# LayerNorm statistics by bn_stats, and a reordered final normalization stage

**Trace summary.** One profiled execution on the slowest core, in us unless ns is written; L12 is line 12 of the kernel. 1 busy time (PEld: TensorE's weight loads), 2 busy tenths in 40 slices (PEclk: granted clock), 3 DMA queues, 4 the chain that ended last, 5 costly groups with the idle time before them and its releaser, 6 DMA issues.

```text
span 2209.5 us, 20687 instructions; the slowest of 8 cores (2193.0 to 2209.5 us)
## 1 busy us (share of the span) xinstructions
PE 1803.2 (82%) x8489; PEld 838.6 (38%) x8489; DVE 249.8 (11%) x448; ACT 640.5 (29%) x645; POOL 151.3 (7%) x231
## 2 busy tenths in 40 slices
PE   2249958888811199999999999999997969889695
PEld 2224434334310144444444444444443424334242
DVE  3520000000046500000000000000000010100101
ACT  3461166655555411111111111111113212222120
POOL 2200030000000000000000000000000010000101
PEclk8559958988855599999999999999998989989898
DMA  8600050000033222222222222222213131221301
GB/s 252 208 1 1 1 153 1 1 1 1 0 133 114 77 95 77 77 77 77 77 77 77 77 77 77 77 77 76 77 58 98 38 99 39 72 68 39 99 24 57
DMA packets 42370, 154.67 MB, mean 70 GB/s; under 512 B 6181, under 2 KB 6182, under 8 KB 36902
## 3 DMA queue, kind: packets, MB, share of 16 engines
q0 software_dynamic: 23984, 84.00, 11.6%
q1 hardware_dynamic: 18294, 69.35, 10.0%
HBM read 103.10 MB, written 16.78 MB: 54 GB/s over the span
## 4 chain that ended last, share of the span: by engine, by line
PE 75%; ACT 7%; DVE 6%; DMA 6%; issue 4%; POOL 1%; SPq 0%; DVEq 0%; ACTq 0%; POOLq 0%
PE PS L931 20%; PE PS L946 19%; PE PS L1071 19%; PE PS L487 5%; PE PS L581 3%; DMA out<-arena 3%; PE PS L596 2%; DMA arena<-patT 1%; ACT arena L625 1%; PE PS L645 1%; DVE arena L333 1%; PE PS L618 1%; PE PS L612 1%; DVE arena L786 1%; DVE arena L795 1%
## 5 line engine op out<-in xcount | busy, mean ns | idle before, releaser
L1071 PE MATMUL PS<-arena 128*128 128x512 bf16 x1956 | 451.4, 386 | 62.3 <-DVE arena L1010 51.4
L931 PE MATMUL PS<-arena 128*128 128x512 bf16 x2048 | 455.2, 381 | 5.4 <-DMA arena<-wu 5.4
L946 PE MATMUL PS<-arena 128*128 128x512 bf16 x1984 | 438.7, 379 | 0.0
L1071 PEld LDWEIGHTS PS<-arena 128*128 128x128 bf16 x1956 | 193.2, 99 | 305.3 <-issue 82.4
L931 PEld LDWEIGHTS PS<-arena 128*128 128x128 bf16 x2048 | 200.9, 98 | 249.0 <-issue 9.1
L955 ACT ACTIVATE arena<-PS,sgc_s 128x1024 bf16<-128x1024 f32 x64 | 71.2, 1113 | 735.6 <-PE PS L940 735.6
L946 PEld LDWEIGHTS PS<-arena 128*128 128x128 bf16 x1984 | 194.2, 98 | 234.1
L1038 ACT ACTIVATE arena<-arena 128x2048 bf16<-128x2048 int8 x64 | 121.7, 1908 | 358.7 <-PE PS L1060 348.7
L625 ACT ACTIVATE arena<-PS 128x1024 bf16<-128x1024 f32 x128 | 129.2, 1024 | 59.5 <-PE PS L612 59.5
L963 DVE TENSOR_TENSOR arena<-arena 128x1024 bf16<-128x1024 bf16 x64 | 44.3, 692 | 851.4 <-ACT arena L958 851.4
L870 PE MATMUL PS<-ident_s,arena 128*128 128x128 bf16 x120 | 14.1, 308 | 135.8 <-ACT arena L852 86.4
(11 more groups left out here) (118 smaller groups left out, 977.6 us busy)
## 6 DMA issues: line engine op xcount, KB each, us to landing
arena<-wg POOLq DMA_DIRECT2D x64, 512.0 KB, 3.5
arena<-wu POOLq DMA_DIRECT2D x64, 512.0 KB, 4.2
arena<-win SPq DMA_DIRECT2D x16, 1024.0 KB, 7.2
arena<-x SPq DMA_DIRECT2D x16, 1024.0 KB, 7.0
arena<-wd SPq DMA_DIRECT2D x64, 256.0 KB, 2.6
arena<-patT SPq DMA_DIRECT2D x16, 512.0 KB, 4.2
x1sp<-arena SPq DMA_DIRECT2D x8, 1024.0 KB, 4.7
arena<-x1sp POOLq DMA_DIRECT2D x32, 256.0 KB, 5.8
```

The lines of the kernel that those rows point to most:

```text
L931: En.matmul(PG[:, half * 512:half * 512 + 512], wgb[:, hc * 128:(hc + 1) * 128], x1nT3[:, hc, half * 512:half * 512 + 512], start=(hc == 0 ...
L946: En.matmul(PU2[:, half * 512:half * 512 + 512], wub[:, hc * 128:(hc + 1) * 128], x1nT3[:, hc, half * 512:half * 512 + 512], start=(hc == ...
L1071: En.matmul(PS[:, j * 512:(j + 1) * 512], fuse3[:, ic, j * 128:(j + 1) * 128], wdb[:, c * 512:(c + 1) * 512], start=(ic == 0), stop=(ic == ...
```

**Old kernel.**

- two timed runs: 2206.55 and 2468.48 us, median 2337.52
- profiled execution: its own time, its span: 2211.0 us, 2209.5 us
- spans of the 8 cores: 2193.0 to 2209.5 us
- TensorE, VectorE, ScalarE, GpSimd busy: 82%, 11%, 29%, 7%
- stage B, first activity to last eviction: about 5 to 147.6 us
- stage G, first load issued to last eviction: 619.2 to 771.2 us
- stage G, VectorE scaling of heads (L709, L715): 281 ns each, 12 to a tile
- stage G, ScalarE scaling of heads (L729, L735): 386 ns each, 4 to a tile
- stage G, VectorE eviction of a transposed tile (L880): 1225 ns each
- stage B, VectorE row sum of a tile (L365): 2276 ns each
- stage B, ScalarE square of a tile (L355): 1898 ns each
- stage B, interval between tiles on the chain (L388 at 92.87 and 108.35 us): 15.5 us

**Computes.**

```python
def layernorm(x):  # eps 1e-5, no weights
    m = mean(x); v = var(x)
    return (x - m) / sqrt(v + eps)

def attn(xn):      # 16 heads of 128, 1024 stored patterns for each head
    q = ((rms_norm(xn) * norm_query_w) @ W_in.T).reshape(B, S, H, D) @ W_q.T
    k = stored_patterns @ W_k.T;  v = stored_patterns @ W_v.T
    probs = softmax(einsum('bshd,hmd->bhsm', q * sigmoid(beta), k))
    a = einsum('bshm,hmd->bshd', probs, v).flatten()
    return rms_norm(a) * norm_retrieved_w + xn

def ffn(xn):       # int8 weights, 2048 -> 8192 -> 2048
    return ((silu((xn @ w_gate) * s_gate) * ((xn @ w_up) * s_up)) @ w_down) * s_down

x = x + attn(layernorm(x))
x = x + ffn(layernorm(x))
```

**Modification.** In stage B the square on ScalarE (with its accumulated sum) and the row sum on VectorE are replaced by four `bn_stats` of 512 columns and one `bn_aggr` on VectorE; the small products behind the square roots move from ScalarE to VectorE. In stage G the same is done for the second LayerNorm; the residual add is split in halves between VectorE and GpSimd; the RMS product has two buffers; and the order in which the helpers are emitted is new, with one iteration less in the pipeline.

```diff
 # stage B
-  Rs: activation(xsq, xt, Square, accum_out=wrk[W+1])          # B_S1
-  Rv: reduce_sum, tensor_scalar (mean), tensor_scalar, tensor_mul, tensor_sub,
-      tensor_scalar, tensor_scalar, reciprocal, reciprocal      # B_V1
+  Rv: bn_stats x4 (512 columns each), bn_aggr,
+      tensor_scalar, tensor_scalar, reciprocal, reciprocal      # B_V1
-  Rs: sqrt, sqrt, mul, mul, add, mul, mul, then the tile        # B_S2
+  Rs: sqrt, sqrt                                                # B_S2
+  Rv: scalar_tensor_tensor, scalar_tensor_tensor, tensor_scalar # B_V1b
+  Rs: the tile (activation Identity, 128x2048, bf16 out)        # B_S2b
 # stage G, helpers
-        def G_S2(j):   # sqrt of the RMS factor, then xar = a1*x + bb
+        def G_xar(j):  # xar = a1*x + bb, waits only for the load and the buffer
+        def G_sqrt(j): # sqrt of the RMS factor
-        def G_V3(j):   # t3 = t0*rms*w; x1 = t3 + xar (2048); reduce_sum(x1); store x1
-        def G_S3(j):   # Square of x1 with accum_out
-        def G_V4(j):   # tensor_scalar, tensor_scalar, tensor_mul, tensor_sub,
-                       # tensor_scalar, reciprocal
+        def G_T3(j):   # t3 = t0*rms*w
+        def G_AD(j):   # x1[:, 0:1024] on VectorE, x1[:, 1024:2048] on GpSimd
+        def G_SP(j):   # store x1
+        def G_BN(j):   # waits for both halves; bn_stats x4, bn_aggr, tensor_scalar, reciprocal
-        def G_S4(j):   # sqrt, mul, mul, then the normalized tile
+        def G_SQ(j):   # sqrt, mul, mul, then the normalized tile
 # stage G, order
-        for k in range(NT + 3):
+        G_load(0)
+        G_load(1)
+        for k in range(NT + 2):
             if k < NT:
-                G_load(k)
+                G_xar(k)
+            if 0 <= k - 1 < NT:
+                G_V2(k - 1)
+            if 0 <= k - 2 < NT:
+                G_BN(k - 2)
+                G_SQ(k - 2)
+                G_T1(k - 2)
+            if k < NT:
                 G_P1(k)
                 G_P1s(k)
                 G_S1(k)
+                if k + 2 < NT:
+                    G_load(k + 2)
             if 0 <= k - 1 < NT:
-                G_V2(k - 1)
-                G_S2(k - 1)
-                G_V3(k - 1)
-                G_S3(k - 1)
+                G_sqrt(k - 1)
+                G_T3(k - 1)
+                G_AD(k - 1)
+                G_SP(k - 1)
             if 0 <= k - 2 < NT:
-                G_V4(k - 2)
-                G_S4(k - 2)
-                G_T1(k - 2)
-            if 0 <= k - 3 < NT:
-                G_SE(k - 3)
+                G_SE(k - 2)
```

More of the change, by code:

```diff
@@ L89, in _build_nc @@
         bbs = ctx.enter_context(nc.sbuf_tensor("bbs_s", [128, NT], F32))
-        wrk = ctx.enter_context(nc.sbuf_tensor("wrk_s", [128, 176], F32))
+        wrk = ctx.enter_context(nc.sbuf_tensor("wrk_s", [128, 224], F32))
         kk = ctx.enter_context(nc.sbuf_tensor("kk_s", [1, 18], F32))
@@ L140, in _build_nc @@
         O_SQG = [reg("sqg0", 65536, 8192, 5, 5), reg("sqg1", 73728, 8192, 5, 5)]
-        O_T3 = reg("t3", 81920, 8192, 5, 5)
+        O_T3 = [reg("t3", 81920, 8192, 5, 5), reg("t3b", 122880, 8192, 5, 5)]
         O_X1 = [reg("x1a", 90112, 8192, 5, 5), reg("x1b", 98304, 8192, 5, 5)]
         O_XA = [reg("xa0", 106496, 8192, 5, 5), reg("xa1", 114688, 8192, 5, 5)]
-        O_SQ2 = [reg("sqln0", 122880, 8192, 5, 5), reg("sqln1", 180224, 8192, 5, 5)]
         O_WRREP = reg("wrrep", 172032, 8192, 5, 5)
@@ L344, in B_load @@
             b_ld_val[j] = sA[j % 3].n
[L346 to L357, removed]
         def B_V1(j):
@@ L361, in B_V1 @@
             W = 32 + j * 16
-            wait(Rv, cS, b_sq_val[j])
+            ST = 176 + (j % 2) * 24
             wait(Rv, sA[j % 3], b_ld_val[j])
-            chain1_val[j] = VC(
[L365 to L373, removed]
+            for i in range(4):
+                if i == 3:
+                    t = vv.tick()
+                    Rv(lambda En, i=i, xt=xt, ST=ST:
+                       En.bn_stats(wrk[:, ST + i * 6:ST + (i + 1) * 6],
+                                   xt[:, i * 512:(i + 1) * 512]).then_inc(vv.h, 1))
+                else:
+                    Rv(lambda En, i=i, xt=xt, ST=ST:
+                       En.bn_stats(wrk[:, ST + i * 6:ST + (i + 1) * 6],
+                                   xt[:, i * 512:(i + 1) * 512]))
+            wait(Rv, vv, t)
+            chain1_val[j] = VC(
+                lambda En, W=W, ST=ST: En.bn_aggr(wrk[:, W + 3:W + 5], wrk[:, ST:ST + 24]),
                 lambda En, W=W: En.tensor_scalar(wrk[:, W + 5:W + 6], wrk[:, W + 4:W + 5],
@@ L383, in B_S2 @@
         def B_S2(j):
-            xt = f32v(O_XT[j % 3], 2048)
-            nqs = bfv(O_NQS[j % 2], 2048)
             W = 32 + j * 16
@@ L389, in B_S2, with B_V1b, B_S2b @@
             t = ss.tick()
[L390 to L403, removed]
+            Rs(lambda En, W=W: En.sqrt(wrk[:, W + 10:W + 11],
+                                       wrk[:, W + 8:W + 9]).then_inc(ss.h, 1))
+            b_sqrt_val[j] = t
+        def B_V1b(j):
+            W = 32 + j * 16
+            wait(Rv, ss, b_sqrt_val[j])
+            chain2_val[j] = VC(
+                lambda En, W=W: En.scalar_tensor_tensor(wrk[:, W + 11:W + 12],
+                                                        wrk[:, W + 10:W + 11], -1.0,
+                                                        wrk[:, W + 3:W + 4],
+                                                        ALU.mult, ALU.mult),
+                lambda En, j=j, W=W: En.scalar_tensor_tensor(bbs[:, j:j + 1],
+                                                             wrk[:, W + 9:W + 10], -1.0,
+                                                             wrk[:, W + 3:W + 4],
+                                                             ALU.mult, ALU.mult),
+                lambda En, j=j, W=W: En.tensor_scalar(a1s[:, j:j + 1], wrk[:, W + 9:W + 10],
+                                                      1.0, None, ALU.add),
+                final=cV)
+        def B_S2b(j):
+            xt = f32v(O_XT[j % 3], 2048)
+            nqs = bfv(O_NQS[j % 2], 2048)
+            W = 32 + j * 16
+            wait(Rs, cV, chain2_val[j])
             if j >= 2:
@@ L439, in _build_nc @@
         b_ld_val = [None] * NT
-        b_sq_val = [None] * NT
-        b_sum_val = [None] * NT
+        b_sqrt_val = [None] * NT
+        chain2_val = [None] * NT
         win_ld[0], win_ld[1] = pre_win_ld
@@ L446, in _build_nc @@
                 B_S2(k - 1)
+                B_V1b(k - 1)
+                B_S2b(k - 1)
                 B_T1(k - 1)
@@ L454, in _build_nc @@
                     B_load(k + 2)
-                B_S1(k)
                 B_V1(k)
@@ L680, in _build_nc @@
         p1val = [None] * NT
+        p1sval = [None] * NT
         sq1val = [None] * NT
         v2val = [None] * NT
+        rsqv = [None] * NT
         xaval = [None] * NT
[L684 to L687, removed]
+        t3val = [None] * NT
+        adv_v = [None] * NT
+        adv_g = [None] * NT
+        dxval = [None] * NT
+        bnval = [None] * NT
         x1nval = [None] * NT
@@ L690, in _build_nc @@
         g_evac_val = [None] * NT
-        p1sval = [None] * NT
         sqd = f32v(O_SQG[0], 2048)
@@ L699, in G_load @@
             g_ld[j] = sA[j % 2].n
+        def G_xar(j):
+            xre = f32v(O_XRE[j % 2], 2048)
+            xar = f32v(O_XA[j % 2], 2048)
+            wait(Rs, sA[j % 2], g_ld[j])
+            if j >= 2:
+                wait(Rs, cG, adv_g[j - 2])
+                wait(Rs, cV, adv_v[j - 2])
+            t = cS.tick()
+            Rs(lambda En, xar=xar, xre=xre, j=j:
+               En.activation(xar, xre, AF.Identity, scale=a1s[:, j:j + 1],
+                             bias=bbs[:, j:j + 1]).then_inc(cS.h, 1))
+            xaval[j] = t
         def G_P1(j):
@@ L723, in G_P1s @@
             if j >= 2:
-                wait(Rs, cV, v3val[j - 2])
+                wait(Rs, cV, t3val[j - 2])
             for hh in range(4):
@@ L757, in G_V2 @@
                 final=cV)
-        def G_S2(j):
-            xre = f32v(O_XRE[j % 2], 2048)
-            xar = f32v(O_XA[j % 2], 2048)
+        def G_sqrt(j):
             W = 32 + j * 16
@@ L765, in G_S2 @@
             Rs(lambda En, W=W: En.sqrt(wrk[:, W + 3:W + 4], wrk[:, W + 2:W + 3]).then_inc(ss.h, 1))
-            wait(Rs, sA[j % 2], g_ld[j])
-            if j >= 2:
[L768 to L774, removed]
-        def G_V3(j):
-            t0 = f32v(O_T0[j % 2], 2048)
-            t3r = f32v(O_T3, 2048)
+            rsqv[j] = t
@@ new lines, in G_T3 @@
+        def G_T3(j):
+            t0 = f32v(O_T0[j % 2], 2048)
+            t3r = f32v(O_T3[j % 2], 2048)
+            W = 32 + j * 16
+            wait(Rv, ss, rsqv[j])
+            wait(Rv, dC, dc_wr)
+            if j >= 2:
+                wait(Rv, cG, adv_g[j - 2])
+            t = cV.tick()
+            Rv(lambda En, t3r=t3r, t0=t0, W=W:
+               En.scalar_tensor_tensor(t3r, t0, wrk[:, W + 3:W + 4], wrrep,
```

(72 more changed lines are left out.)

**Effect.** About level: a run takes 0.28% less time than it did.

The kernel is a little faster: the ratio of after to before is 0.9972, 95% interval 0.996 to 0.9984. On 2206 us that is 6.2 us less (3.5 to 8.8). The medians over all runs are 2207.92 us before (38 runs) and 2202.06 us after (39 runs).

The account below looks back on a forecast made before the run. In stages B and G TensorE mostly waits; stage G was bound by a VectorE-ScalarE loop of 18.2 us. Intervals return 16 us, the fill takes 9, G nets 7, B 1 to 2: from 2206.5 to 2198 us, range 2185 to 2211.

Parts of the forecast that it names:

- The loop of stage G: Stage G: statistics, ScalarE steps up to the root, product, half add and eviction sum to a 16.0 us interval, 2.2 less.
- It returns about 16 us: Stage G: shorter intervals, six full ones and the shorter last ones, together save about 16 us.
- The fill gives 9 back: Start of stage G: first product waits for two tiles of scaling and squares, until about 641, costing 9 us.
- 1 to 2 us less in all: Stage B: four small operations go, one comes, statistics cost slightly more, two hand-overs are added; 1 to 2 us less.
- The way to a slower kernel: Stage G: GpSimd's half add over 4.5 us holds the statistics, interval beyond 18.2, about 2216 us; slower by over 2%: 0.02.
- For a gain over 2% the interval would have to fall to about 11 us, which the ScalarE order forbids: Stage G: the interval would need about 11 us, ruled out by ScalarE's order; chance of faster by over 2%: 0.03.

**Why the prediction was nearly right.**

The forecast was 2198 us from 2206.5, a gain of 8.5 us; measured was a gain of 6.2 us (ratio 0.9972, interval 0.996 to 0.9984). The mechanism was right. Two terms were mis-sized: what the shorter intervals of stage G return was put 3.6 us too high and stage B's gain some 3 us too low. That the total came so near is in part luck, since the two errors have opposite signs.

**The main cause.** The change is worth little because in stage G, taken from the last attention eviction to the first feed-forward matmul, one part takes back most of what the other gives. With the new statistics alone, in the old order, stage G fell from 158.8 to 150.4 us, since the row sum and the square left the loop, and the kernel, with the statistics of stage B changed too, took 2190.83 and 2192.82 us. With the new order, the split add and the second product buffer as well, stage G took 155.45 us: the first product came 9.15 us later and the first interval between products was 16.4 us in place of 12.1, against 5.1 us gained in the other six intervals and 3.3 in the tail. The split has little part in this: without it, in the new order, stage G took 155.8 us. The new order with the old statistics was not run. What holds the new order at 16.3 us an interval is the place of one 0.19 us instruction: the root of the RMS factor of tile k-1 stands on ScalarE behind the normalized tile of k-2 and the head scaling and square of k. With that root alone moved ahead of them, the intervals fell from 16.3 to 11.7 us, VectorE's idle time before the eight products from 34.4 to 0.9 us, stage G from 155.45 to 121.8, and the kernel to 2162.53 us (one execution). The rest of the gain is stage B's: with stage B alone changed its intervals were 15.03 us against 15.64, and with stage G alone changed 15.61.

**The loop of stage G: right.** The prediction summed the new interval to 16.0 us, by following ScalarE's program order from the statistics to the root; the changed kernel shows 16.2 to 16.6. Missing was that the statistics wait for GpSimd's half add: the prediction let VectorE's own work after the product (2.9 us) set that step, and GpSimd's half ended 0.9 us after it.

**"It returns about 16 us" over the intervals and the tail: too much, the term that was furthest off.** Measured are 9.55 us over the seven intervals between products and 2.85 us in the tail, 12.4 in all. The prediction took six full intervals of 18.2 us at 2.2 us each, 13.2 us. The trace of before has only five such intervals, of 17.9 to 18.5 us; its first and last were 14.9 us:

```profile
631.49 2.36 DVE arena L786
...
646.43 2.36 DVE arena L786
...
664.34 2.36 DVE arena L786
...
752.21 2.36 DVE arena L786
```

The first products of the kernel before are 14.94 us apart and the next 17.91. In the changed kernel the first interval is 16.43 us (645.89 to 662.32), so there the change loses 1.5 us; each of the five full ones gains 1.5 to 2.2, 9.1 together. So the six that the prediction put at 13.2 us returned 7.65, while the last interval (1.9) and the tail (2.85) returned more than the 2.8 left for them.

**"The fill gives 9 back": right,** 9.15 us, from 13.3 to 22.45 between the last attention eviction and the first product. In the kernel before, ScalarE squares tiles 0 and 1 (L746, the second at 625.13) and loads the activation table that the root needs, 1.28 us, while the first tile is on its way, and then does its residual pass (L772):

```profile
625.13 1.91 ACT L746 ACTIVATE arena<-arena 128x2048 f32<-128x2048 f32 x1
...
627.15 1.28 ACT L765 ACT_TABLE_LOAD   x1
...
629.21 2.09 ACT L772 ACTIVATE arena<-arena,bbs_s,a1s_s 128x2048 f32<-128x2048 f32 x1 [0.57 <-DMA arena<-x]
```

In the changed kernel the residual pass comes first and waits for that load, so all this lies on the path; the table was not foreseen. No run put only the first residual pass back behind the squares.

**Stage B, "1 to 2 us less in all": too little.** Its intervals fell by 0.6 us, 4.2 over seven of them; its last eviction came 3.7 us earlier, and 5.3 with stage B alone changed, as the first tile was later in the one execution and earlier in the other. The chain of waits of the kernel before, then of the changed kernel, one tile each from the statistics to the normalized tile:

```profile
88.39 2.29 DVE wrk_s L365
...
90.78 0.17 DVE m1s_s L366
...
92.87 0.20 ACT wrk_s L388
...
94.18 2.10 ACT arena L408
```

```profile
87.34 1.87 DVE wrk_s L358 x3
89.20 0.60 DVE wrk_s L354
...
89.90 0.28 DVE wrk_s L362
...
91.31 0.20 ACT wrk_s L375
...
92.55 2.10 ACT arena L406
```

From the statistics to the roots the path went from 4.48 to 3.97 us: four statistics (2.47) are longer than the row sum (2.29), and one aggregate in place of four small operations, each 0.26 us of such a chain, more than pays for it. The prediction named these operations. It also charged two hand-overs between ScalarE and VectorE, but the step from roots to tile went from 1.31 to 1.24 us: here the hand-overs cost no more than the waits between the ScalarE operations that left. The square that left ScalarE was off the path, as the prediction, which gave it no term, assumed; the loop there runs through the folds and the transposes.

**The way to a slower kernel** was, for the prediction, that GpSimd's half add takes over 4.5 us and holds the statistics. It took 3.15, over twice VectorE's 1.23, but the split made next to no difference: with the whole add on VectorE stage G took 155.8 us against 155.45. The Trainium skill, GPSIMD Engine Reference, section Engine selection, puts GpSimd at about twice VectorE's time for operations with two inputs; the trace agrees for GpSimd's 2.33 us when it starts first against VectorE's 1.23 (1.9 times).

**"For a gain over 2% the interval would have to fall to about 11 us, which the ScalarE order forbids": right,** and shown: with the root moved ahead on ScalarE the interval was 11.7 us, and the kernel took 2162.53 us against 2206.

**What to carry to other kernels.**

In a software pipeline the order of emission is a dependency like any other: for every small operation whose result another engine waits for, ask what stands in front of it on its own in-order engine, and emit it as soon as its input is there. Price a new order over its fill and drain too, and read the real first and last intervals from the trace, since with eight tiles a fill that is 9 us longer eats five intervals' gains of 1.8 us. And try the parts of a change apart: here the new statistics alone (2191 and 2193 us) were better than the whole change (about 2200 us).

**What was not expected of the hardware.**

- The two halves of an add of 128x2048 float32 on VectorE and GpSimd hardly overlap: 3.42 us for both, against 2.29 us for the whole on VectorE; the half that starts second takes 3.14 to 3.17 us and the first 1.23 (VectorE) or 2.33 (GpSimd). The Trainium skill, GPSIMD Engine Reference, section Key points, says that GpSimd shares its SBUF interfaces (SBUF is the on-chip memory that holds the tiles) with VectorE and that there is contention with VectorE instructions with two SBUF inputs; the trace agrees. No run here measured GpSimd's add with VectorE idle.
- Mean and variance by four `bn_stats` of 512 float32 columns and one `bn_aggr` take 2.47 and 0.28 us on VectorE, against 2.29 us for a row sum of 2048 columns. The variance costs VectorE 0.5 us more than the sum alone, and saves ScalarE a pass of 1.91 us and its accumulator read of 0.19.
